# Quantisation and feed-forward in one stage, inner width in three parts

### What is the reference?

```python
xn = layernorm(x)
x = x + mamba(xn) + ffn(xn)

def fp4_quant_dequant(x):              # blocks of 16 along the last dim
    scale = max(max(abs(xb)) / 6, 1e-12)
    return GRID[searchsorted(MID, abs(xb / scale))] * sign(xb) * scale

def fp4_linear(x, w):                  # both operands are quantised
    return fp4_quant_dequant(x) @ fp4_quant_dequant(w).T

def ffn(x):                            # w_gate, w_up (2816, 1024), w_down (1024, 2816)
    h = silu(fp4_linear(x, w_gate)) * fp4_linear(x, w_up)
    return fp4_linear(h, w_down)

def mamba(resid):                      # D = 1024, E = 2048, state 16
    x = rmsnorm(resid); skip = x @ skip_w.T
    x = silu(causal_conv4(x @ in_w.T))
    delta = softplus(x @ wd1.T @ wd2.T)
    y = selective_scan(x, delta, x @ wb.T, x @ wc.T, -exp(A_log)) + x
    return resid + (y * silu(skip)) @ out_w.T
```

### What does the change do?

The two stages become one list of chains. The inner width is cut into parts of 8, 7 and 7 blocks of 128. The chains are weights (`W`), tokens (`X`) and now gated units too (`H`, one for each part and tile, three per tile), and all run through the same chain of engines, one per round. The weights of part 1 are spread between the units of part 0, those of part 2 between the units of part 1; part 2 lies where part 0 lay. The quantisation of the units has the multiplies on GpSimd. Each unit's down product is added to the running sum on VectorE, and the sum goes to DRAM and back for each part. The matmuls of a unit have 512 or 448 columns, and one PSUM buffer for each of gate, up, down and transposes. The input weights are cast straight into their place in SBUF during part 2, so that only tokens are loaded ahead of `project`. All transfers are issued by the SyncE queue.

```diff
+    def quantise_and_feed(NO, NPRE, wall, pj):
+        NT, NU = NO + NPRE, 3 * NO
+        PARTS = ((0, 8), (8, 7), (15, 7))
+        MID = 21 * 1024
...
+        def weights_of(p):
+            b0, nb = PARTS[p]
+            return ([("W", wt, b0 + i, 0, D, gu_w[p][:, q, :, i * 128:(i + 1) * 128])
+                     for q, wt in enumerate((wg, wu)) for i in range(nb)]
+                    + [("W", wdn, d, b0 * 128, nb * 128, dn_w[p][:, 0:nb, d * 128:(d + 1) * 128])
+                       for d in range(8)])
+        w0, w1, w2 = weights_of(0), weights_of(1), weights_of(2)
+        lead, first_at = (4, (17, 20, 23)) if NPRE else (6, (27, 29, 31))
+        chains = w0 + w1[:lead]
+        for tt, r in enumerate(first_at):
+            chains.insert(r, ("X", tt))
+        w1, PER = w1[lead:], NO - 5
+        spread_over = lambda w, t, n: w[t * len(w) // n:(t + 1) * len(w) // n] if t < n else []
         for tt in range(NO):
-            chains += [tt] + rest[tt * len(rest) // NO:(tt + 1) * len(rest) // NO]
+            chains += spread_over(w1, tt, PER) + spread_over([("X", t) for t in range(3, NO)], tt, PER - 1)
+            chains.append(("H", tt))
+        for tt in range(NO):
+            chains.append(("H", NO + tt))
+            chains += spread_over(w2, tt, PER)
+        chains += [("H", 2 * NO + tt) for tt in range(NO)]
         NC = len(chains)
...
+        seg1_at = {u: at[u] - 2 for u in range(NU)}
+        seg0_at = {u: at[u] - (2 if u > 0 and at[u] - at[u - 1] == 1 else 3) for u in range(NU)}
+        half0_at = {u: at[u] + 3 for u in range(NU)}
+        half1_at = {u: at[u] + 4 for u in range(NU)}
...
+        norm_at = {place[tt] - 2: tt for tt in range(NO)}
+        if NPRE:
+            room = [r for r in range(stat_at[1] + 4, at[NO] - 1) if r not in norm_at]
+            for k in range(NPRE):
+                norm_at[room[k * len(room) // NPRE]] = NO + k
...
+        NB = 8
...
+        ps_g = ps("f_psg", [128, CH])
+        ps_u = ps("f_psu", [128, CH])
+        ps_d = ps("f_psd", [128, CH])
+        ps_t = ps("w_pst", [128, 8, 128], BF16)
...
+                def load_xq(sp, u):
+                    if u >= 4:
+                        sp.wait_ge(f_u.sem, 2 * (u - 3))
+                    if u < NO:
+                        sp.wait_ge(st_q.sem, 16 * (u + 1))
+                    sp.dma_start(out=xq[u % 4][:].rearrange("p a b -> p (a b)"), in_=sxq[u % NO]).then_inc(
+                        f_x[u % 4].up(16), 16)
+                def load_sum(sp, u):
+                    tt = u % NO
+                    if u >= 5:
+                        sp.wait_ge(f_st[u % 5].sem, 16 * (u // 5))
+                    if u < NO:
+                        sp.wait_ge(st_r.sem, 16 * (tt + 1))
+                    else:
+                        sp.wait_ge(f_st[(u - NO) % 5].sem, 16 * ((u - NO) // 5 + 1))
+                    sp.dma_start(out=rt[u % 5][:], in_=racc[tt * 128:(tt + 1) * 128, :]).then_inc(
+                        f_r[u % 5].up(16), 16)
+                def store_sum(sp, u):
+                    tt = u % NO
+                    sp.wait_ge(f_s.sem, 2 * (u + 1))
+                    sp.dma_start(out=racc[tt * 128:(tt + 1) * 128, :], in_=rt[u % 5][:]).then_inc(
+                        f_st[u % 5].up(16), 16)
...
+                def product(v, u, s):
+                    k, sl, c = 2 * u + s, seg_width(u), at[u]
+                    if s == 0:
+                        v.wait_ge(w_ml.sem, c - NB + 1)
+                    v.wait_ge(f_u.sem, k + 1)
+                    v.tensor_tensor(xs[c % NB][:, s * sl:(s + 1) * sl], hbuf[k % 2][:, :sl], ps_u[:, :sl],
+                                    ALU.mult)._wait_ge(f_h.sem, k + 1).then_inc(f_p.up())
+                def add_down(v, u, h):
+                    r = rt[u % 5][:, h * CH:(h + 1) * CH]
+                    if h == 0:
+                        v.wait_ge(f_r[u % 5].sem, 16 * (u // 5 + 1))
+                    v.tensor_tensor(r, ps_d[:], r, ALU.add)._wait_ge(f_dn.sem, 2 * u + h + 1).then_inc(f_s.up())
...
+                for r in range(ROUNDS):
                     if r < NC:
                         loaded(v, r)
                         v.tensor_reduce(scale(r, 0), x3(r), axis=AX.X, op=ALU.max,
                                         apply_absolute_value=True).then_inc(w_mx.up())
-                    if c >= 0:
+                    for u in unit_at(seg0_at, r - 1):
+                        if seg1_at[u] > r - 1:
+                            product(v, u, 0)
+                    for u in unit_at(seg1_at, r - 1):
+                        product(v, u, 1)
+                    for u in unit_at(half1_at, r - 1):
+                        if u + 1 == NU or half0_at[u + 1] > r - 1:
+                            add_down(v, u, 1)
+                    for u in unit_at(half0_at, r - 1):
+                        add_down(v, u, 0)
+                    c = r - 2
+                    if 0 <= c < NC:
                         half_round(v, c, ALU.add)._wait_ge(w_ab.sem, c + 1).then_inc(w_rd.up())
-                    if c >= 0:
                         half_round(v, c, ALU.subtract)._wait_ge(w_rd.sem, 2 * c + 1).then_inc(w_rd.up())
+                    for u in unit_at(seg0_at, r):
+                        if seg1_at[u] == r:
+                            product(v, u, 0)
+                    for u in unit_at(half1_at, r):
+                        if u + 1 < NU and half0_at[u + 1] == r:
+                            add_down(v, u, 1)
                     if r < NC:
                         v.reciprocal(scale(r, 1), scale(r, 0))._wait_ge(w_sc.sem, r + 1).then_inc(
                             w_rc.up())
...
+                def gate_up(pe, u, s):
+                    k, p, sl = 2 * u + s, u // NO, seg_width(u)
+                    x, gu = xq[u % 4], gu_w[p]
+                    if s == 0:
+                        pe.wait_ge(f_x[u % 4].sem, 16 * (u // 4 + 1))
+                        if u % NO == 0:
+                            pe.wait_ge(w_ev.sem, chain_turn(last_w[p]) + 1)
+                    if k >= 1:
+                        pe.wait_ge(f_h.sem, k)
+                    for kd in range(8):
+                        mi = pe.matmul(ps_g[:, :sl], x[:, kd, :], gu[:, 0, kd, s * sl:(s + 1) * sl],
+                                       start=(kd == 0), stop=(kd == 7))
+                    mi.then_inc(f_g.up())
+                    if k >= 1:
+                        pe.wait_ge(f_p.sem, k)
+                    for kd in range(8):
+                        mi = pe.matmul(ps_u[:, :sl], x[:, kd, :], gu[:, 1, kd, s * sl:(s + 1) * sl],
+                                       start=(kd == 0), stop=(kd == 7))
+                    mi.then_inc(f_u.up())
+                def down(pe, u, h):
+                    nb = PARTS[u // NO][1]
+                    pe.wait_ge(w_ev.sem, chain_turn(at[u]) + 1)
+                    if 2 * u + h >= 1:
+                        pe.wait_ge(f_s.sem, 2 * u + h)
+                    for b in range(nb):
+                        mi = pe.matmul(ps_d[:], hqT[u % 2][:, b, :], dn_w[u // NO][:, b, h * CH:(h + 1) * CH],
+                                       start=(b == 0), stop=(b == nb - 1))
+                    mi.then_inc(f_dn.up())
...
+                    if r - 1 in z_of:
+                        turn_tokens(pe, z_of[r - 1])
+                    for u in unit_at(seg0_at, r):
+                        gate_up(pe, u, 0)
+                    if 0 <= r - 3 < NC:
+                        turn_chain(pe, r - 3)
+                    for u in unit_at(half1_at, r):
+                        down(pe, u, 1)
+                    for u in unit_at(seg1_at, r):
+                        gate_up(pe, u, 1)
+                    for u in unit_at(half0_at, r):
+                        down(pe, u, 0)
...
+                        op = act.activation(out=pj.inw[:, et, a, :], in_=x[:, cols], func=AF.Copy,
+                                            scale=normw_sb[:, a:a + 1])
...
                 for r in range(ROUNDS):
+                    if r - 1 in z_of:
+                        turned(act, z_of[r - 1])
+                    for u in unit_at(seg0_at, r):
+                        silu(act, u, 0)
+                    if 0 <= r - 3 < NC:
+                        evict(act, r - 3)
+                    for u in unit_at(seg1_at, r):
+                        silu(act, u, 1)
                     if r < NC:
                         if r >= 2:
                             act.wait_ge(w_rd.sem, 2 * (r - 1))
                         act.activation(out=big[r % 2][:, :width(r)], in_=xs[r % NB][:, :width(r)],
                                        func=AF.Abs, scale=BIG)._wait_ge(w_dv.sem, r + 1).then_inc(w_ab.up())
-                    if 0 <= r - 3 < NC:
-                        evict(act, r - 3)
+                    if r in z_of:
+                        norm(act, z_of[r])
                     if r < NT:
                         sums(act, r)
-                    if r == NT + 1:
```

(121 more changed lines are left out.)

675 lines of the change are left out of this document (232 added, 443 removed).

### What does the profiler show before the change?

One profiled execution on the slowest core, in us unless ns is written; L12 is line 12 of the kernel. 1 busy time (PEld: TensorE's weight loads), 2 busy tenths in 40 slices (PEclk: granted clock), 3 DMA queues, 4 the chain that ended last, 5 costly groups with the idle time before them and its releaser, 6 DMA issues. The chain is left out here.

```text
span 3071.9 us, 64259 instructions; the slowest of 8 cores (3057.1 to 3071.9 us)
## 1 busy us (share of the span) xinstructions
PE 2035.3 (66%) x23726; PEld 1346.5 (44%) x23726; DVE 2547.1 (83%) x2594; ACT 2286.0 (74%) x3133; POOL 1849.6 (60%) x1626
## 2 busy tenths in 40 slices
PE   1223388998889845666666666663676666677777
PEld 1122255554444434555555555562343333344443
DVE  6888856676788857989898988994999999889994
ACT  6978855554455567998899889894888888788882
POOL 6988921111367736345334434403999999889983
PEclk9999999999999956766676676676989889889888
DMA  6757644445534391000100100006210110522222
GB/s 209 237 195 252 224 136 150 147 132 181 189 135 155 149 203 48 25 25 20 38 20 20 33 25 20 20 2 145 81 39 26 26 39 24 89 82 73 68 87 90
DMA packets 139963, 296.11 MB, mean 96 GB/s; under 512 B 34032, under 2 KB 64960, under 8 KB 137728
## 3 DMA queue, kind: packets, MB, share of 16 engines
q1 hardware_dynamic: 126912, 247.07, 26.2%
q0 software_dynamic: 12736, 44.83, 4.8%
HBM read 202.86 MB, written 89.00 MB: 95 GB/s over the span
## 5 line engine op out<-in xcount | busy, mean ns | idle before, releaser
L1806 DVE TENSOR_TENSOR_SCAN s_hb<-s_ab,h_sb,s_psu 128x896 f32<-128x896 f32 (+1 forms) x512 | 820.5, 1662 | 89.5 <-PE s_psu L1585 77.8
L1340 DVE SCALAR_TENSOR_TENSOR pf_E<-pf_E,pf_psu 128x1344 f32<-128x1344 f32 x512 | 776.5, 1552 | 109.5 <-PE pf_psu L1198 58.6
L1847 POOL TENSOR_TENSOR s_hcb<-s_hb,s_Crep 128x896 bf16<-128x896 f32 (+1 forms) x512 | 765.8, 1525 | 127.5 <-DVE s_hb L1806 120.0
L1275 ACT ACTIVATE pf_E<-pf_D,A_sb 128x1344 f32<-128x1344 f32 x512 | 704.7, 1427 | 77.1 <-DVE pf_E L1340 73.5
L1198 PE MATMUL pf_psu<-pf_Bd,pf_dxT 128*128 128x64 bf16 x10752 | 544.0, 220 | 269.6 <-DVE pf_E L1340 259.9
L1198 PEld LDWEIGHTS pf_psu<-pf_Bd,pf_dxT 128*128 128x128 bf16 x10752 | 487.4, 116 | 345.6 <-issue 343.4
L1768 ACT ACTIVATE s_ab<-s_dt,A_sb 128x896 f32<-128x896 f32 (+1 forms) x512 | 439.3, 871 | 34.1 <-DVE s_hb L1806 32.5
L1585 PE MATMUL s_psu<-s_Bd,s_dxT 128*128 128x64 bf16 x5632 | 275.8, 202 | 190.3 <-DVE s_hb L1806 175.1
L1585 PEld LDWEIGHTS s_psu<-s_Bd,s_dxT 128*128 128x128 bf16 x5632 | 235.1, 104 | 335.8 <-issue 315.9
L1291 POOL TENSOR_SCALAR pf_dt<-pf_dt 128x512 f32<-128x512 f32 x90 | 119.2, 1325 | 407.3 <-ACT pf_dt L1223 406.0
L1595 PE MATMUL s_psy<-s_hcb,eye_sb 128*128 128x512 bf16 (+1 forms) x768 | 264.5, 410 | 31.1 <-POOL s_hcb L1847 29.0
(11 more groups left out here) (169 smaller groups left out, 3866.8 us busy)
## 6 DMA issues: line engine op xcount, KB each, us to landing
w_xl<-x_pre SPq DMA_DIRECT2D x42, 512.0 KB, 5.7
sxc<-c_xc SPq DMA_DIRECT2D x48, 448.0 KB, 2.5
pf_xct<-sxc SPq DMA_DIRECT2D x15, 1344.0 KB, 6.9
w_x<-wg SPq DMA_DIRECT2D x22, 512.0 KB, 5.1
w_xl<-x_own SPq DMA_DIRECT2D x22, 512.0 KB, 4.9
w_x<-wu SPq DMA_DIRECT2D x22, 512.0 KB, 3.8
w_x<-wdn SPq DMA_DIRECT2D x16, 512.0 KB, 5.0
f_wl<-inwT POOLq DMA_DIRECT2D x16, 512.0 KB, 5.3
```

The costliest lines, as they stand in the source:

```text
L1275: act.activation(out=Eb[k % 4][:], in_=Db[et % 2][:, t0:t0 + CW], func=AF.Exp, scale=A_sb[:, col:col + 1])._wait_ge(b_cs.sem, et + 1).then ...
L1340: v.scalar_tensor_tensor(Eb[k % 4][:], Eb[k % 4][:], 1.0, ps_u[k % 2][:, 0:CW], ALU.mult, ALU.mult, accum_out=acc[:, col, c:c + 1])._wait_ ...
L1806: v.tensor_tensor_scan(hb[k % 4][:, 0:width(w)], ab[k % 4][:, 0:width(w)], ps_u[k % 2][:, 0:width(w)], h0_sb[:, col:col + 1], ALU.mult, AL ...
L1847: pool.tensor_tensor(hcb[k % 4][:, 0:wd], hb[k % 4][:, 0:wd], Crep[:, n, 0:wd], ALU.mult)._wait_ge(s_h.sem, k + 1).then_inc(s_hc.up())
```

### How fast was the old version?

| | |
|---|---|
| time, runs | 3068.31 us median (3068.23 to 3146.52) |
| profiled execution's own time | not given apart; its span, of the slowest core, is 3071.9 us |
| span of the even cores 0, 2, 4, 6 | 3058.5, 3061.2, 3057.1, 3057.5 us |
| span of the odd cores 1, 3, 5, 7 | 3071.9, 3069.2, 3062.8, 3066.4 us |
| core 1, busy share of the span | TensorE 66%, VectorE 83%, ScalarE 74%, GpSimd 60% |
| core 0, 1040 to 1080 us | TensorE busy 35.23 of 40 us (feed-forward) |
| core 0, 1080 to 1120 us | TensorE busy 23.19 of 40 us, DMA 295 GB/s (loads of the projection) |
| core 1, VectorE product of the feed-forward, 128x384 | mean 517 ns |
| core 1, VectorE sum of the feed-forward, 128x1024 | mean 1219 ns |

### What happened to the run time?

The kernel now needs 1.8% more time.

The changed kernel is slower: ratio 1.0185 to the kernel before, with a 95% interval of 1.0169 to 1.0202. Its best runs took 3127.5 and 3128.8 us against 3068.2 to 3071.5 us; medians of all runs (3187.0 and 3071.5 us) also hold runs that a lower clock on some cores had disturbed, and those are left out of every ratio.

What follows compares the result with a forecast made beforehand. Odd cores set the end: VectorE bounds mixed rounds, TensorE the later units. 165 + 157 + 132 + 229 us plus drain make about 695 against 783, 85 us less; later stages untouched, so 2985 us, range 2935 to 3045.

Steps and rivals of the forecast that it cites:

- quantising leaves TensorE idle and the feed-forward leaves GpSimd idle: Odd cores, before the change: quantising bound by GpSimd (35.5 of 40 us, TensorE 15), feed-forward by TensorE (38.0, GpSimd 7.8).
- the change fills the one's idle time with the other's work: Merged stage, odd cores: TensorE's idle time takes the other stage's work; about 695 us against 783, 85 us less.
- Their rounds are bound by VectorE: 12 units among weights and tokens: 4.06 us a chain, 2.5 us more a unit; 26 us a part 0 unit, 22 part 1.
- the 289 of the sum: Odd cores, 12 units among weights and tokens: 157 us for part 0 plus 132 us for part 1.
- The strongest way to the other side: Merged stage: fixed order, single PSUM buffers, sum's three DRAM crossings cost 150 us, giving 3,135 us; slower had chance 0.06.
- the units that follow one another: Odd cores: 21 units bound by TensorE, 12.2 and 10.5 us each with transposes, 229 us together.
- The rounds ahead of the first unit: Odd cores: about 33 rounds before any unit, 4.35 us each plus filling and statistics, 165 us.
- The drain of the last unit's chain and the token load: End of the merged stage, odd cores: last chain drains in 10 to 15 us, with a short token load.
- The even cores were forecast to gain 120 us: Even cores, with more TensorE work, gain about 120 us by the same count as the odd cores.

### Why was the prediction wrong?

The forecast was 2985 us, faster; measured were 3127 us, slower. The main cause is the fixed order of work on two engines: with the same instructions in another order on VectorE (roundings and reciprocal ahead of the units' products) and on ScalarE (norm ahead of silu, eviction and magnitude) the kernel took 3061 instead of 3127 us. That is nearly half of the 142 us between forecast and result. The projection then starts at 986 instead of 1162 us on core 0, an even core, and at 761 instead of 842 us on core 1, an odd one (769 to 770 us on the other odd cores); before the change it was at 1110 and 781.5 us.

- That quantising leaves TensorE idle and the feed-forward leaves GpSimd idle, each bound by another engine, was right. That the change fills the one's idle time with the other's work was right in sum only: from 240 to 280 us of core 1, where weights and units are mixed, all engines were busy for about half of the time.
- The failed step is "Their rounds are bound by VectorE": the rounds in which units lie among weights and tokens were priced at the sum of VectorE's durations, 26 us for a unit of the first part of the inner width with its weights. A round's length was set by a path through four engines that serve in order: norm (ScalarE), turn of the tokens, gate and up (TensorE), product, roundings, reciprocal (VectorE), multiply (GpSimd), magnitude (ScalarE), norm. On core 1 the 30 mixed rounds of the first part took 262 us instead of 157, and 25 of the second part 157 us, where 132 were forecast for all of them. The Trainium skill says on the page "TensorE: Matmul & The Clock Gate", under "Architectural detail: the array is 16× 32×32, not 1× 128×128", that ScalarE and VectorE are strict first-in first-out queues. The trace agrees: VectorE stood 10.6 us at a product with a reciprocal ready behind it.
- The price was not VectorE's own either: 58 chains at 4.06 us and 12 units at 2.5 us make 265 us, and not the 289 of the sum.
- There are two such paths. The first leads through the product and the reciprocal: with the reciprocal moved ahead alone the kernel took 3084.8 us. The second is shorter and needs no unit: norm, turn of the tokens, their eviction, turn of the weights out of the same PSUM buffer, its eviction, magnitude, norm. With the norm moved ahead alone the kernel took 3095 to 3101 us.
- The strongest way to the other side named fixed order, single PSUM buffers and the sum's three passes together, and gave it 6% for slower by more than 2%, 34% for anything but faster by more than 2%. The fixed order is shown. The sum's traffic was not it: with seven eighths of the columns left out of what of the sum is stored and loaded between the parts the kernel took 3123.5 us, 4 us less. The one buffer for turned tiles is part of the second path (the kernel before had two), but a second buffer was not tried. That this way's figure of 3,135 us lies near the result is in part chance: it took 87 us from the mixed rounds and 63 from the units that follow one another; the former lost 130, and the latter took some 24 less than forecast.
- The clock was not reckoned with at all. The granted clock read 0.63 to 0.80 from 200 to 440 us of core 1, so TensorE was for much of the time at the lower level of 1.2 GHz; the first eight matmuls of 512 columns behind an idle time took up to 3.6 us there, against 1.9 at the upper level, and TensorE stood idle for half of that stretch. By an estimate from the durations this is worth at most 38 us of the 105 that the mixed rounds of the first part lost. With additional transposes, which raised the clock of an even core from 0.75 to 0.91, that core's span fell by 22 us and the time of the slowest core stayed at 3127.8 us; with the two orders changed the clock rose to 0.89 by itself. The Trainium skill states on the same page, under "What's actually happening", that the throttled level is the default and activity releases it; these two runs agree.
- The units that follow one another were priced too high: 61 and 168 us were forecast, 50 and 155 measured. The sum for them was bound by the right engine (TensorE busy 35 of 40 us and, in the third part, 40 of 40), and its surplus of some 24 us hides that much of the loss elsewhere. The rounds ahead of the first unit took 14 us more than forecast, 179 instead of 165.
- The drain of the last unit's chain and the token load were put at 12 us and took 40. From the last down matmul to the first of the projection it is 11.4 us on core 1, and was 10.3 before, so the shorter load did not shorten this wait. The last lines of core 1's stage in the changed kernel show where the rest went:

```profile
808.96 22.99 SPq L359 DMA_DIRECT2D racc<-f_r  x4
...
812.68 1.06 ACT L705 ACTIVATE wd2T_sb<-w_r 64x1024 bf16<-64x1024 f32 x1 [2.94 <-DMA w_r<-wd2T]
...
813.64 0.90 ACT L668 ACTIVATE f_hqT<-w_pst 128x896 bf16<-128x896 bf16 x1
...
814.78 3.15 PE L572 MATMUL f_psd<-wall,f_hqT 128*128 128x512 bf16 x7 [6.70 <-ACT f_hqT L668]
...
832.26 3.80 SPq L772 DMA_DIRECT2D wall<-sxp  x3
```

An eviction (L668) that the down matmuls wait for stands behind a cast (L705) that waits for its load. The first three token loads, free to start with the last up matmul at 789 us, are issued at 832 us, behind the stores of the last sums (L359) on the one queue. How much each is worth was not tried.
- The even cores were forecast to gain 120 us. They lost 52 at the start of the projection, and with both orders changed they gained 124 (1110 to 986 us on core 0). The number is that of the forecast; its working is not shown to be right by that. From 200 to 500 us of core 0 VectorE was then busy for 222 of 300 us, and the 49 mixed rounds of the first part took 304 us, where the prices of 4.06 us a chain and 2.5 us a unit give 239 (an estimate). On core 1 66 us against the forecast remain even then, 56 of them in the first part's mixed rounds, which hold the turns of 21 prefix tiles besides. GpSimd waits there 77 us for VectorE's maximum, behind products that wait for silu or the up matmuls; whether this sets their length was not tried, and stays open.

### What carries over to other kernels?

Before two stages are merged, follow one round through all engines in program order, and add up the path from an instruction back to the same instruction of the next round. A round is at least as long as that sum, and at least as long as the busiest engine's work; where the path comes back only after several rounds, the sum is shared among them. Put last in each engine's list what waits for another engine's long work, and first what others wait for; then look at the waits again, since the next path shows only when the first is open. When after such a merge all engines are half busy and their longest waits name each other in a circle, look for the instruction that was ready and stood behind one that was not.

### What was unexpected of the hardware?

The granted clock reads 1.00 in the first 160 us of core 1, where TensorE does only short bursts of transposes; yet eight of them take 1.01 us of busy time there (9.11 us for 72 from 120 to 160 us), as eight do where the clock reads 0.63, and 0.61 us where the gate and up matmuls had just run at length. So a 1.00 in a stretch ahead of the first drop does not show that the upper level was in force; durations do.
